# Latent attention's first pairs: weight transfers, PSUM homes of turned queries and first turns, and the order of the engines' lists

## The diff under test

- Transfers: the gate weights go in two parts, the first 8 of 12 blocks as soon as the first half's queries are through with their weights' place, and ahead of `kckv`; the up weights go in two parts; the down weights go ahead of `aw` and wait for an earlier event.
- PSUM: the turned queries of pairs 4 to 7 lie in bank 6 instead of 7, the second half's ranks in bank 7 instead of 6, and the first two turned blocks of pair 0's probabilities in bank 6.
- TensorE's list: the turns of pair 0, the scores of pairs 2 and 3 and the mixes of pair 0 stand in another order among the steps of the second half's queries.
- ScalarE's and VectorE's lists are reordered to match. Three roundings instead of one stand ahead of VectorE's `normed(2)` and none behind it; the last pair has one instead of two, the tail five instead of four.

```diff
@@ -243,7 +243,8 @@
     kcq_loaded = [sem(f"kcq_loaded{i}") for i in range(2)]
     qw_loaded = [sem(f"qw_loaded{i}") for i in range(2)]
     wo_loaded = [sem(f"wo_loaded{i}") for i in range(2)]
-    fw_loaded = [sem(f"fw_loaded{i}") for i in range(3)]
+    fw_loaded = [sem(f"fw_loaded{i}") for i in range(5)]
+    fw_part = {0: 0, 4: 1, NFD: 2, NFD + 3: 3, 2 * NFD: 4}
     gw_loaded = [sem(f"gw_loaded_{k}") for k in "qkvo"]
     def mm(pe, o, lhsT, rhs, first, last):
@@ -333,7 +334,9 @@
     qb_bank = lambda n: (2 if n < 4 else 4) + n % 2
-    qrT_bank = lambda n: 4 + n % 2 if n < 4 else 7
+    qrT_bank = lambda n: 4 + n % 2 if n < 4 else 6
+    rank_bank = lambda hf: 6 + hf
+    et_bank = lambda n: 6 if n < 2 else 4 + n % 2
     s_parts = ((0, 2, LB), (2, 3, LB), (3, 4, LAST))
@@ -365,12 +368,14 @@
         elif k < 2:
             pe.wait_ge(S["exp_ready"], 2 * g + 1 + k)
-        if n < 4:
+        if n == 1:
+            pe.wait_ge(S["et_ready"], 1)
+        elif n in (2, 3):
             pe.wait_ge(S["qb_used"], n + 5)
-        else:
+        elif n >= 4:
             pe.wait_ge(S["et_ready"], n - 1)
         for i, j in enumerate(et_blocks(k)):
-            ins = pe.transpose(ps[:, 4 + n % 2, i * P:(i + 1) * P], Ex[:, g % 2, j * P:(j + 1) * P], ident)
+            ins = pe.transpose(ps[:, et_bank(n), i * P:(i + 1) * P], Ex[:, g % 2, j * P:(j + 1) * P], ident)
         if k == 3 and g:
             ins = turn_ctx(pe, g - 1, 4 + n % 2, P)
         ins.then_inc(S["et_full"], 1)
@@ -388,6 +393,8 @@
         if k == 0 and g and g + 2 < NP0:
             pe.wait_ge(S["lat_ready"], g)
         n = 4 * g + k
+        if n == 0:
+            pe.wait_ge(S["qrT_ready"], NP0)
         pe.wait_ge(S["et_ready"], n + 1)
         for j in et_blocks(k):
             own, keys = ET[:, j, :], kv[:, j, :]
@@ -438,7 +445,7 @@
         n = 4 * g + k
         w = len(et_blocks(k)) + (k == 3 and g > 0)
         act.wait_ge(S["et_full"], n + 1)
-        act.copy(ET[:, 4 * k:4 * k + w, :].rearrange("p j r -> p (j r)"), ps[:, 4 + n % 2, 0:w * P]).then_inc(S["et_ready"], 1)
+        act.copy(ET[:, 4 * k:4 * k + w, :].rearrange("p j r -> p (j r)"), ps[:, et_bank(n), 0:w * P]).then_inc(S["et_ready"], 1)
@@ -468,8 +475,8 @@
         for _ in range(count):
             d = sized[0]
             sized[0] += 1
-            if d % NFD == 0:
-                act.wait_ge(fw_loaded[d // NFD], 16)
+            if d in fw_part:
+                act.wait_ge(fw_loaded[fw_part[d]], 16)
             if d >= NFS:
                 act.wait_ge(S["fr_whole"], d - NFS + 1)
             act.activation(fr_m[d % NFS], pair_of(fw, d), ACT.Abs, scale=RU).then_inc(S["fr_sized"], 1)
@@ -582,7 +589,7 @@
-    R_LEAD, R_PAIR, R_TAIL, R_NET = 1, (0, 2, 2, 2, 2, 2, 2), 4, 1
+    R_LEAD, R_PAIR, R_TAIL, R_NET = 3, (0, 0, 2, 2, 2, 2, 1), 5, 1
     assert R_LEAD + sum(R_PAIR) + R_TAIL + R_NET == 3 * NFD
     block = ctx.enter_context(nc.Block())
@@ -603,9 +610,13 @@
             sp.dma_start(wqr[:, hf], a["wqr"][hf]).then_inc(qw_loaded[hf], 16)
             sp.dma_start(wkr[:, hf], a["wkr"][hf]).then_inc(qw_loaded[hf], 16)
+        sp.wait_ge(S["q_full"], 1)
+        sp.dma_start(fw[:, 0, 0:8], a["fgate"][:, 0:8]).then_inc(fw_loaded[0], 16)
+        sp.wait_ge(S["q_full"], 2)
+        sp.dma_start(fw[:, 0, 8:NFQ], a["fgate"][:, 8:NFQ]).then_inc(fw_loaded[1], 16)
         sp.dma_start(kckv, a["kckv"]).then_inc(S["kckv_loaded"], 16)
-        sp.wait_ge(S["q_full"], 2)
-        sp.dma_start(fw[:, 0], a["fgate"]).then_inc(fw_loaded[0], 16)
+        sp.wait_ge(S["qb_full"], 4)
+        sp.dma_start(fw[:, 1, 0:6], a["fup"][:, 0:6]).then_inc(fw_loaded[2], 16)
         sp.dma_start(wo[:, 0:4], a["wo"][:, 0:4]).then_inc(wo_loaded[0], 16)
         sp.dma_start(seen, a["seen"]).then_inc(S["small_loaded"], 16)
         sp.dma_start(a_bias, a["a_bias"].unsqueeze(0).to_broadcast([T, 2, D])).then_inc(S["small_loaded"], 16)
@@ -617,11 +628,11 @@
             sp.dma_start(r_eb, a["r_eb"].unsqueeze(0).to_broadcast([T, E1])).then_inc(S["small_loaded"], 16)
             sp.dma_start(r_io, a["iota"].unsqueeze(0).to_broadcast([T, E1])).then_inc(S["small_loaded"], 16)
         sp.wait_ge(S["qb_full"], NP0)
-        sp.dma_start(fw[:, 1], a["fup"]).then_inc(fw_loaded[1], 16)
+        sp.dma_start(fw[:, 1, 6:NFQ], a["fup"][:, 6:NFQ]).then_inc(fw_loaded[3], 16)
         sp.dma_start(wo[:, 4:8], a["wo"][:, 4:8]).then_inc(wo_loaded[1], 16)
-        sp.wait_ge(S["qabs_ready"], 2)
+        sp.wait_ge(S["qabs_full"], 2)
+        sp.dma_start(fw[:, 2], a["fdown"]).then_inc(fw_loaded[4], 16)
         sp.dma_start(aw, a["aw"]).then_inc(S["aw_loaded"], 16)
-        sp.dma_start(fw[:, 2], a["fdown"]).then_inc(fw_loaded[2], 16)
         sp.wait_ge(S["wo_used"], 1)
         sp.dma_start(gwq[:, 0], a["gwq"][0]).then_inc(gw_loaded[0], 16)
@@ -729,11 +740,7 @@
                 pe.wait_ge(kcq_loaded[hf], 16)
                 pe.wait_ge(S["qT_ready"], hf + 1)
             if j >= 2:
-                if hf:
-
-                    pe.wait_ge(S["et_ready"], j - 1)
-                else:
-                    pe.wait_ge(S["qb_used"], n - 1)
+                pe.wait_ge(S["qb_used"], n - 1)
             for gg in range(2):
                 ins = mm(pe, ps[side[gg], qb_bank(n), 0:DCQ], qT[:, j, gg * T:(gg + 1) * T], kcq[:, hf, j, gg, :], True, True)
             ins.then_inc(S["qb_full"], 1)
@@ -747,7 +754,7 @@
                 pe.wait_ge(S["qr_added"], n - 3)
                 pe.wait_ge(S["qrT_ready"], n)
                 if n == 4:
-                    pe.wait_ge(S["qabs_ready"], 1)
+                    pe.wait_ge(S["et_ready"], 2)
             for c in range(NQ):
                 cols = slice(c * P, (c + 1) * P)
                 ins = pe.transpose(ps[:, qrT_bank(n), cols], qa[:, n % 2, cols], ident)
@@ -762,9 +769,9 @@
             if j == 0:
                 pe.wait_ge(qw_loaded[hf], 32)
                 if hf:
-                    pe.wait_ge(S["qrd_ready"], 1)
+                    pe.wait_ge(S["qabs_ready"], 1)
             for c in range(NQ):
-                ins = mm(pe, ps[:, 6, j * P:(j + 1) * P], wqr[:, hf, j, c].rearrange("p g r -> p (g r)"), qrT[:, j, c, :], c == 0, c == NQ - 1)
+                ins = mm(pe, ps[:, rank_bank(hf), j * P:(j + 1) * P], wqr[:, hf, j, c].rearrange("p g r -> p (g r)"), qrT[:, j, c, :], c == 0, c == NQ - 1)
             if j == 3:
                 ins.then_inc(S["qrd_full"], 1)
@@ -799,37 +806,47 @@
         half_scores(pe, 1, 0)
         queries_turn(1)
         half_scores(pe, 1, 1)
+        turn_probs(pe, 0, 0)
         q_big(4)
         q_big(5)
-        turn_probs(pe, 0, 0)
+        turn_probs(pe, 0, 1)
+        half_scores(pe, 2, 0)
         q_big(6)
         q_turn(4)
+        q_big(7)
+        q_turn(5)
+        half_scores(pe, 2, 1)
         q_rank(4)
-        turn_probs(pe, 0, 1)
-        q_turn(5)
-        half_scores(pe, 2, 0)
-        q_big(7)
-        q_rank(5)
         q_turn(6)
         turn_probs(pe, 0, 2)
+        q_rank(5)
+        q_turn(7)
         turn_probs(pe, 0, 3)
         q_rank(6)
-        q_turn(7)
-        half_scores(pe, 2, 1)
         q_rank(7)
+        mix(pe, 0, 0)
+        turn_probs(pe, 1, 0)
+        mix(pe, 0, 1)
+        turn_probs(pe, 1, 1)
+        half_scores(pe, 3, 0)
+        mix(pe, 0, 2)
+        mix(pe, 0, 3)
         q_abs(1)
-        for g in range(1, NP0 - 1):
-            if g >= 2:
+        turn_probs(pe, 1, 2)
+        turn_probs(pe, 1, 3)
+        half_scores(pe, 3, 1)
+        for g in range(2, NP0 - 1):
+            if g >= 3:
                 half_scores(pe, g + 1, 0)
-                project(pe, g - 2)
+            project(pe, g - 2)
+            if g >= 3:
                 half_scores(pe, g + 1, 1)
             for k in range(3):
                 mix(pe, g - 1, k)
                 if k == 2:
                     mix(pe, g - 1, 3)
                 turn_probs(pe, g, k)
-            if g >= 2:
-                project_out(pe, g - 2)
+            project_out(pe, g - 2)
             turn_probs(pe, g, 3)
         g = NP0 - 1
         project(pe, g - 2)
@@ -1140,7 +1157,7 @@
             act.wait_ge(S["qrd_full"], hf + 1)
             if hf == 0:
                 act.wait_ge(S["cleared"], 1)
-            blocks = ps[:, 6, :].rearrange("p (j r) -> p j r", r=P)
+            blocks = ps[:, rank_bank(hf), :].rearrange("p (j r) -> p j r", r=P)
             act.copy(qrd[LOW, :, LOW], blocks[LOW, :, LOW])
             act.copy(qrd[HIGH, :, HIGH], blocks[HIGH, :, HIGH]).then_inc(S["qrd_ready"], 1)
@@ -1180,29 +1197,35 @@
         exps(0)
         et_copy(act, 0, 0)
-        turned_copy(4)
         exps(1)
         et_copy(act, 0, 1)
+        turned_copy(4)
         turned_copy(5)
+        round_sizes(act, 1)
         turned_copy(6)
+        round_sizes(act, 1)
+        turned_copy(7)
         et_copy(act, 0, 2)
         et_copy(act, 0, 3)
-        round_sizes(act, R_LEAD)
-        turned_copy(7)
-        round_sizes(act, 1)
+        exps(2)
```

(32 more changed lines are left out.)

## What the kernel has to compute

```python
def _L0_xattn_ref(hidden_q, kv_c, Wq, w_kc_q, w_kc_kv, W_qr, W_kr, Wo):
    DIM_Q, H, K, D_C, D_CQ, R = (512, 16, 128, 128, 384, 64)
    q_hk = (hidden_q @ Wq.T).reshape(Bv, Sv, H, K)
    q_big = jnp.einsum('bshk,hkq->bshq', q_hk, w_kc_q)
    q_big = _apply_rope(q_big, sin_q[None, :, None, :], cos_q[None, :, None, :])
    kv_r = _apply_rope(kv_c, sin_k[None], cos_k[None])
    q_r = jnp.einsum('bshq,hqr->bhsr', q_big, W_qr)
    k_r = jnp.einsum('bld,hdr->bhlr', kv_r, W_kr)
    attn = jax.nn.softmax(jnp.einsum('bhsr,bhlr->bhsl', q_r, k_r), axis=-1)
    ctx_c = jnp.einsum('bhsl,bld->bhsd', attn, kv_r)
    ctx_lat = jnp.einsum('bhsd,hkd->bhsk', ctx_c, w_kc_kv)
    return ctx_lat.transpose(0, 2, 1, 3).reshape(Bv, Sv, H * K) @ Wo.T

x = x + _L0_xattn_ref(_layernorm(x), ctx_512, ...)
x = x + _L0_attn_ref(_layernorm(x), ...)
x = x + _L0_ffn_ref(_layernorm(x), ...)      # its weights are rounded to float8 values
x = x + _L1_xattn_ref(...); x = x + _L1_attn_ref(...); x = x + _L1_ffn_ref(...)
```

## Where the time went without the edit

| | |
|---|---|
| time, median of 3 runs (lowest to highest) | 235.97 us (235.13 to 236.22) |
| the profiled execution's own time | 236.22 us |
| its span on the profiled core, the slowest | 234.4 us (cores 229.7 to 234.4) |
| TensorE (PE) busy | 211.0 us, 90% |
| VectorE (DVE) busy | 143.3 us, 61% |
| ScalarE (ACT) busy | 95.2 us, 41% |
| transfers | 60.96 MB, mean 260 GB/s |

### One profiled run, no edit

The page is one execution under the profiler, slowest core; times in us unless marked ns, Lnnn a source line. Parts: engine busy times, 40 slices in busy tenths (PEclk is TensorE's granted clock), DMA queues, the critical chain, the costliest instruction groups (busy, mean ns, idle before and its releaser), DMA issues.

```text
span 234.4 us, 3956 instructions; the slowest of 8 cores (229.7 to 234.4 us)
## 1 busy us (share of the span) xinstructions
PE 211.0 (90%) x1603; PEld 150.7 (64%) x1603; DVE 143.3 (61%) x324; ACT 95.2 (41%) x206; POOL 6.6 (3%) x13
## 2 busy tenths in 40 slices
PE   8667699797889799999999988999899999999994
PEld 8324686566888789988885565486653343877462
DVE  1315955656269999999998896776551135227400
ACT  3011153155683797697953353224312113012320
POOL 1000000131000000000000000000000010000000
PEclk9999999999799999999999999999999999999999
DMA  6999999999999999417053999999999999993000
GB/s 155 305 325 321 319 351 318 355 302 288 245 322 351 340 323 347 159 48 313 0 182 92 304 272 201 324 365 347 333 324 327 302 348 361 324 321 166 0 3 22
DMA packets 8462, 60.96 MB, mean 260 GB/s; under 512 B 1764, under 2 KB 2532, under 8 KB 5500
## 3 DMA queue, kind: packets, MB, share of 16 engines
q1 hardware_dynamic: 8364, 60.64, 79.8%
q10 hardware_dynamic: 80, 0.07, 0.1%
HBM read 60.57 MB, written 0.13 MB: 259 GB/s over the span
## 4 chain that ended last, share of the span: by engine, by line
PE 48%; DMA 34%; DVE 9%; SPq 4%; ACT 2%; issue 2%; DVEq 0%
PE ps L250 41%; DMA hBg<-in_hBg 13%; DMA wkr<-in_wkr 9%; DMA fw<-in_fgate 7%; DMA fsc<-in_fsc 5%; PE ps L373 4%; SPq L644 1%; DVE fw L485 1%; DVE fw_q L486 1%; DVE s_st L1340 1%; PE ps L790 1%; ACT Ex L1163 1%; PE ps L926 1%; SPq L595 1%; PE ps L302 0%
## 5 line engine op out<-in xcount | busy, mean ns | idle before, releaser
L250 PE MATMUL ps<-kv,ET 128*128 128x128 f32 x182 | 24.3, 282 | 0.0
L441 ACT COPY ET<-ps 128x512 f32<-128x512 f32 (+2 forms) x32 | 16.9, 537 | 15.9 <-PE ps L373 13.9
L250 PEld LDWEIGHTS ps<-kv,ET 128*128 128x128 f32 x182 | 23.2, 199 | 0.0
L485 DVE TENSOR_TENSOR fw<-fw,fr_m 128x1024 f32<-128x1024 f32 x17 | 20.8, 1225 | 0.6
L486 DVE TENSOR_TENSOR fw_q<-fw,fr_m 128x1024 bf16<-128x1024 f32 x17 | 20.8, 1225 | 0.6
L475 ACT ACTIVATE fr_m<-fw 128x1024 bf16<-128x1024 f32 x18 | 19.1, 1062 | 1.8 <-DMA fw<-in_fgate 1.8
L1163 ACT ACTIVATE Ex<-ps,s_st 128x804 f32<-128x804 f32 (+2 forms) x24 | 16.7, 707 | 6.7 <-DVE s_st L1343 6.6
L373 PE MATMUL ps<-head,Ex 128*128 128x128 f32 x104 | 16.9, 282 | 2.2 <-ACT ET L441 1.6
L1340 DVE TENSOR_REDUCE s_st<-ps 128x1 f32<-128x804 f32 (+2 forms) x24 | 15.7, 702 | 3.0 <-PE ps L250 2.9
L373 PEld LDWEIGHTS ps<-head,Ex 128*128 128x128 f32 x104 | 12.6, 144 | 5.2 <-issue 3.2
L250 PE MATMUL ps<-kvT_hi,qabs_hi 128*128 128x402 f32 (+1 forms) x32 | 12.4, 387 | 0.0
(11 more groups left out here) (249 smaller groups left out, 401.7 us busy)
## 6 DMA issues: line engine op xcount, KB each, us to landing
wq<-in_wq SPq DMA_DIRECT2D x4, 1024.0 KB, 16.5
wo<-in_wo SPq DMA_DIRECT2D x2, 2048.0 KB, 25.2
gwv<-in_gwv SPq DMA_DIRECT2D x2, 2048.0 KB, 20.2
gwk<-in_gwk SPq DMA_DIRECT2D x2, 2048.0 KB, 16.9
gwo<-in_gwo SPq DMA_DIRECT2D x2, 2048.0 KB, 26.9
kcq<-in_kcq SPq DMA_DIRECT2D x2, 1536.0 KB, 19.5
fw<-in_fgate SPq DMA_DIRECT2D x1, 3072.0 KB, 15.8
fw<-in_fup SPq DMA_DIRECT2D x1, 3072.0 KB, 22.6
```

Of the source, the lines that this page charges most:

```text
L250: return pe.matmul(o, lhsT, rhs, start=first, stop=last, skip_group_check=True)
L441: act.copy(ET[:, 4 * k:4 * k + w, :].rearrange("p j r -> p (j r)"), ps[:, 4 + n % 2, 0:w * P]).then_inc(S["et_ready"], 1)
L485: link(dve.tensor_tensor(pair_of(fw, d), pair_of(fw, d), mark, ALU.add))
```

## Timing with the edit

Run time went down by 1.5%.

| | before | after |
|---|---|---|
| time, median of 6 runs each | 235.76 us | 231.75 us |
| ratio, with its 95% interval | | 0.985 (0.981 to 0.990) |
| span of the slowest core, profiled execution | 234.4 us | 229.1 us |
| mean span of the eight cores, profiled execution | 231.6 us | 228.2 us |

A forecast was written before the change was run, and what follows sets the result against it. Bound: three engines' in-order lists handing work to each other. 6.5 us idle plus 1.7 us clock minus 2.2 us left gave 6.0 us, rounded down to 5.8 for a snag: 230.2 us, between 228.0 and 233.6 us.

The forecast's parts named there:

- The bound and the sum for the first pairs: 40 to 80 us: 6.54 us TensorE idle plus about 1.7 us clock bound the gain at 8.2 us; 6.0 us expected.
- The waits: First pairs: gate weights landing 15.83 us after issue, pair 3's maxima behind two roundings, pair 1's exponentials behind a rotation.
- The condition for the other side: ScalarE, first pairs: gate weights landing late stop it ahead of the last turned queries; about 237.5 us; slower given 0.05.
- that the rounding moved into VectorE's tail has room: VectorE's tail: the work moved there, one rounding of under 3 us, was said to fit.
- the gain would arrive whole at the end: Downstream: the end's transfer, its queue gated by TensorE's progress, starts earlier by as much, so the whole gain arrives.
- the transfer that the prediction had named as the end's: Kernel's end: it hangs on a transfer issued at 180.22 us that took 29.99 us, expected to start earlier.

## Afterwards

### Why the prediction was right on the first pairs and missed the tail

The main cause of the measured gain (235.76 to 231.75 us, ratio 0.985) is that TensorE no longer waits for the other engines' lists between 40 and 80 us: in the mean of the eight cores its idle time there went from 5.55 to 0.81 us, and the first layer's output, x, comes 6.06 us earlier (122.07 to 116.01 us). Of these, 2.42 us were lost at once, between x and the layer norm that reads it, as VectorE came late from the weight roundings moved behind the last pair.

The table tells the runs apart by stage, each from one profiled execution, as means of the eight cores. The first stage starts at pair 0's exponentials, ahead of the reordered part. The third row is the changed kernel with the one rounding that had gone to the tail put back.

| kernel | pair 0's exponentials to x | x to second norm | second to third norm |
|---|---|---|---|
| before | 82.90 us | 0.51 us | 16.59 us |
| changed | 76.97 us | 2.93 us | 17.10 us |
| one rounding put back | 76.70 us | 0.51 us | 16.58 us |
| new lists, old transfers | 81.74 us | 2.93 us | 17.71 us |
| old lists, new transfers | 82.31 us | 0.51 us | 16.59 us |

The gain in the first pairs takes both halves of the change: both together bring 5.9 us there, the new lists without the new transfers 1.2 us, the new transfers without the new lists 0.6 us.

- **The bound and the sum for the first pairs: the waits were right, the size partly by luck.** The prediction took 6.5 us of idle time and 1.7 us of clock from one core's windows, called the 8.2 us a bound and expected 6.0 us; x came 6.06 us earlier in the mean of the cores. But that core (7) was the one of the eight whose x came last, and the only one with the loss of clock. There x came 8.87 us earlier, more than the bound: 0.36 us of idle time was left and not 2 us, and 1.0 us was won outside these windows and the clock. Core 1 had 5.03 us of idle time and no loss of clock, and x came 4.67 us earlier. A bound read from the worst core and a remainder set too high happened to meet at the mean. The idle time saved is 4.7 us in the mean and the clock 0.2 us; what the last 1.1 us are, no run separates.
- **The waits were named rightly.** The exponentials of pair 1 were forecast at 44.6 us and came at 44.62 us in the mean. The scores of pair 4 were forecast at 71.5 us, from core 7's rows, and came there at 69.06 us; the 71.33 us of core 5 agree by chance, as 2.17 us of them are a wait for wo, the output projection's weights, that the new transfers' order brought and that nothing had forecast. Moving the roundings ahead of pair 3's maxima, on top of the new transfers alone, filled the stretch of 70 to 80 us and brought x 2.38 us earlier.
- **The condition for the other side did not hold, and the number that was to come of it is half luck.** If the gate weights landed late, ScalarE's list would stop at its size (its part of a rounding) ahead of the last turned queries, and the time would be about 237.5 us. With the old transfers put under the new lists ScalarE stopped for 3.5 to 5.4 us and the time was 238.4 us. But x still came 1.6 us earlier than in the kernel before; slower than it the run became by the late norm and the clock behind it, 3.5 us together, which the condition did not contain. The Trainium skill, page "DMA: Bandwidth & Descriptors", section "Queues, rings and completion order", says that each transfer engine takes the descriptors of a ring in their order. By that rule the trace agrees: the gate weights, put ahead of kckv, no longer hold up the size at 49.95 us, and wo, now behind the up weights, landed 27.56 us after its issue and within 21.2 us when put ahead of them again.
- **The step that failed: that the rounding moved into VectorE's tail has room.** It had none, neither as it was moved nor in the kernel before, where VectorE of core 7 had no gap of over 0.2 us from 98 us on until the norm at 124.9 us. With one piece fewer in the last pair, ScalarE's list also sized one piece fewer ahead of the last exponentials; VectorE found no mark that a size was done and idled 2.58 us (on core 7 from 101.1 to 103.7 us), its tail ended 2.7 us after x had come (118.23 against 115.55 us), and TensorE stood 2.4 us. With that one rounding put back the norm came 0.5 us after x instead of 2.9 us, and the time was 230.7 us beside 236.5 us of the kernel before on the same chip: 5.75 us, where the forecast had 5.8 us and the change itself brought 4.0 us.
- **The clock took its share of the same miss.** Behind that idle stretch the granted clock was 0.66 to 0.73 in 120 to 125 us on cores 1, 2, 3 and 7 and 1.00 on the others, and from the second norm to the third these four took 17.94 us where the others took 16.25 us. With the rounding put back all eight stayed at 1.00. The Trainium skill, page "TensorE: Matmul & The Clock Gate", section "Part 1: The HAM clock gate", gives the array 1.2 GHz after idling and 2.4 GHz when busy. The trace agrees in that 2.4 us without work came ahead of each fall, and a mean of 0.66 can be a mixture of these two; but the other four cores, idle for as long, stayed at 1.00.
- **That the gain would arrive whole at the end held only in part.** In the changed kernel 3.64 us reached the second norm and 3.40 us the end, so little was lost behind it. With the rounding put back, 3.66 us more at the third norm were 0.85 us more at the end of the profiled execution. Waits for scales (1.1 to 2.5 us on five cores) and for the transfer that the prediction had named as the end's (1.0 to 2.1 us on three cores) took about 1.8 us of that in the mean. This transfer did start 9.7 us earlier on core 7, as predicted, and held up no product there; on cores 4 and 5 it took 31.5 and 31.9 us, 29.99 us in the row that the prediction read. The last 1.0 us was a clock of 0.82 to 0.86 in 170 to 180 us on cores 0 to 3. As far as these runs show, it belongs to the chip of that run and not to the kernel: the same cores lost 1.2 to 2.5 us there in all three other kernels profiled on it.

### What to carry to other kernels

When a piece of background work moves from one slot to another, move its producer's slot too, and check the engine that makes its input: the same work at the same cost came 2.4 us late because its mark was made one slot later. A reordering whose lists reach a buffer earlier needs the transfer of that buffer moved with it: alone the one half brought the first pairs 1.2 us and the other 0.6 us, both together 5.9 us. Read the bound of a gain from all cores, and set one milestone ahead of the changed stage and one at its end; the start of the kernel differs from run to run, and its end mixes the gain with what later stages give back. The kernel with the new lists and the old transfers shows why: it was slower than the one before, though its first pairs were faster.

### What the runs showed of the hardware that I had not expected

- The same 2.4 us of idle TensorE, at nearly the same time, cost four cores 1.7 us more through the clock and the other four nothing (17.94 against 16.25 us from the second norm to the third).
- What a removed wait gave at x, the clock took back behind it. With wo put ahead of the up weights x came 2.4 us earlier on core 5, counted from pair 0's exponentials, and that core's span stayed as it was (229.2 against 229.1 us): 0.9 us went into a later start, and at a clock of 0.66 in 120 to 125 us it took 17.92 instead of 16.25 us from the second norm to the third.
- Four cores of one chip had a lower clock in the same stage (from the fifth norm to the last, 38.4 to 39.7 us against 37.2 us) in the profiled executions of four different kernels. A difference between two kernels that are profiled on two chips may be the chips'.
